# Causal attention: another order of the pipeline's steps around the transposes of the shift

## The diff under test

The positions in CAUSAL_AT are new; the pieces themselves, the tiles, the waits and the step of 62 positions stay. In the stream of TensorE, between the last scores of a batch (position 69) and the transposes of its shift (position 74), there now stand three pieces of other batches that are issued at the same step: the last transposed score (132, which is 8 in the step), norm of the next batch (8) and the third value group (134 and 135, which are 10 and 11). The first projection (13) now stands behind the transposes of the shift and ahead of the fourth value group (138, 139) and v (15). The scores are spaced evenly by three.

```
 CAUSAL_AT = dict(
     step=62,
     center=0,
-    norm=6,
-    low=8,
-    project=[16, 19, 22, 25, 26, 29, 32, 35],
-    v=13,
-    shift=67,
-    keep_shift=69,
-    scores=[21, 24, 27, 29, 33, 36, 39, 44, 45, 48, 51, 53, 58, 59, 63, 65],
-    shifted=[76, 79, 82, 85, 88, 91, 95, 98, 101, 104, 107, 110, 114, 116, 119, 122],
-    values=[98, 99, 109, 110, 121, 122, 133, 134],
-    end=[143, 150, 156, 162, 168, 177])
+    norm=8,
+    low=12,
+    project=[13, 18, 22, 25, 28, 31, 34, 38],
+    v=15,
+    shift=74,
+    keep_shift=75,
+    scores=[24, 27, 30, 33, 36, 39, 42, 45, 48, 51, 54, 57, 60, 63, 66, 69],
+    shifted=[82, 85, 88, 91, 95, 98, 102, 106, 109, 112, 115, 118, 121, 124, 128, 132],
+    values=[105, 106, 116, 117, 134, 135, 138, 139],
+    end=[149, 156, 162, 168, 174, 183])
```

## The program it belongs to

```
x = x + _L0_attn_b_ref(_layernorm(x, axis=-1), Wkqv, bkqv, Wp, bp)   # x: 8 x 256 x 128

def _L0_attn_b_ref(x, Wkqv, bkqv, Wp, bp):          # D = 128, 16 heads
    y = einsum('bnd,hde->bhne', x, Wkqv) + bkqv
    k, q, v = y[..., :D], y[..., D:2*D], y[..., 2*D:]
    A = einsum('bhnd,bhmd->bhnm', q, k) / sqrt(D)
    A = softmax(where(tril, A, -inf))
    sa = einsum('bhnm,bhmd->bnhd', A, v)
    return sa @ Wp + bp
```

## Baseline

| what | before |
|---|---|
| median of 3 runs | 868.3 us (867.88 to 868.59) |
| the profiled execution | 868.77 us, span 867.0 us |
| mean granted TensorE clock | 0.892 |
| TensorE matmul busy over the span | 706.7 us, 82% |
| VectorE busy over the span | 508.7 us, 59% |
| ScalarE busy over the span | 370.0 us, 43% |
| GpSimd busy over the span | 341.1 us, 39% |
| causal stage, 420 to 700 us: TensorE matmul busy | 251.62 us of 280 |

### Profiler output for the unedited kernel

The page is one execution under the profiler, slowest core; times in us unless marked ns, Lnnn a source line. Parts: engine busy times, 40 slices in busy tenths (PEclk is TensorE's granted clock), DMA queues, the critical chain, the costliest instruction groups (busy, mean ns, idle before and its releaser), DMA issues. The chain is left out here.

```text
span 867.0 us, 16849 instructions
## 1 busy us (share of the span) xinstructions
PE 706.7 (82%) x5072; PEld 572.6 (66%) x5073; DVE 508.7 (59%) x1383; ACT 370.0 (43%) x841; POOL 341.1 (39%) x492
## 2 busy tenths in 40 slices
PE   1888888888694999993589998999998545999991
PEld 1666666665393888882476876877786334888881
DVE  3667777776275555554666566665663354555554
ACT  5266666666441333333324544544453312333332
POOL 1555554555024666651012222222222114666640
PEclk9989999998755999997669899999998756999996
DMA  8400000000010111123000000000000101111115
GB/s 298 195 1 1 2 0 0 0 0 1 9 50 19 44 47 42 43 40 109 1 1 3 1 3 2 0 1 1 0 1 1 34 25 24 46 45 45 42 34 155
DMA packets 24192, 29.59 MB, mean 34 GB/s; under 512 B 4177, under 2 KB 20178, under 8 KB 23634
## 3 DMA queue, kind: packets, MB, share of 16 engines
q1 hardware_dynamic: 19026, 18.51, 6.6%
q0 software_dynamic: 5120, 10.50, 4.7%
HBM read 20.47 MB, written 8.39 MB: 33 GB/s over the span
## 5 line engine op out<-in xcount | busy, mean ns | idle before, releaser
L375 POOL TENSOR_SCALAR_AFFINE_SELECT cw_probs<-cw_probs 128x256 f32<-128x256 f32 x128 | 52.2, 409 | 176.3 <-ACT cw_probs L417 175.3
L1305 POOL DMA_INDIRECT y_dram<-m_ys,m_dst_row x80 | 78.7, 984 | 69.5 <-DVE m_ys L1255 69.5
L1216 ACT COPY m_hid_t<-m_ps 128x256 f32<-128x256 f32 x80 | 29.8, 372 | 156.2 <-PE m_ps L1175 156.2
L853 POOL DMA_INDIRECT m_xs<-xn_dram,m_src_row x80 | 77.5, 968 | 45.7 <-issue 20.7
L520 DVE TENSOR_REDUCE a_row_max<-a_ps_s 128x2 f32<-128x512 f32 x128 | 84.8, 685 | 15.9 <-PE a_ps_s L627 14.3
L417 ACT ACTIVATE cw_probs<-c_ps_st 128x512 f32<-128x512 f32 (+1 forms) x128 | 62.6, 492 | 67.7 <-PE c_ps_st L578 63.9
L1183 PEld LDWEIGHTS m_ps<-down_w,m_hid_t 128*128 128x128 f32 x640 | 82.8, 191 | 11.0 <-issue 4.7
L1183 PE MATMUL m_ps<-down_w,m_hid_t 128*128 x640 | 85.1, 276 | 1.3 <-DVE m_hid_t L1247 1.3
L357 POOL TENSOR_TENSOR a_k_st<-a_k_all,consts 96x256 fp32r<-96x256 f32 x128 | 73.7, 611 | 29.2 <-DVE a_k_all L508 29.2
L421 ACT ACTIVATE a_probs<-a_ps_st 128x512 f32<-128x512 f32 x128 | 73.2, 598 | 18.4 <-PE a_ps_st L661 16.8
L1247 DVE COPY m_hid_t<-m_ps 128x256 f32<-128x256 f32 x80 | 34.0, 425 | 57.1 <-PE m_ps L1175 57.1
(11 more groups left out here) (235 smaller groups left out, 1867.4 us busy)
## 6 DMA issues: line engine op xcount, KB each, us to landing
m_y<-y_dram SPq DMA_DIRECT2D x16, 256.0 KB, 5.0
gate_lo<-in_gate_w SPq DMA_DIRECT2D x1, 2048.0 KB, 10.1
up_lo<-in_up_w SPq DMA_DIRECT2D x1, 2048.0 KB, 14.6
down_w<-in_down_w SPq DMA_DIRECT2D x1, 2048.0 KB, 19.0
xn_dram<-m_xn SPq DMA_DIRECT2D x8, 256.0 KB, 2.4
m_xs<-xn_dram,m_src_row POOLq DMA_INDIRECT x80, 2.6
y_dram<-m_ys,m_dst_row POOLq DMA_INDIRECT x80, 2.3
cw_probs<-in_c_wqT SPq DMA_DIRECT2D x1, 1024.0 KB
```

The source lines that it names most:

```text
L375: pool.affine_select(out=diag, in_=diag, compare_op=ALU.is_ge, fill=0.0, base=0, pattern=[[0, 2], [1, P]], channel_multiplier=-1).then_inc ...
L853: pool.indirect_dma_start(out=xs[t % RING][:, :], out_offset=None, in_=xn_dram[:, :], in_offset=bass.IndirectOffsetOnAxis(ap=src_row[:, t: ...
L1305: pool.indirect_dma_start(out=y_dram[:, :], out_offset=bass.IndirectOffsetOnAxis(ap=dst_row[:, t - 2:t - 1], axis=0), in_=ys[(t - 2) % RIN ...
```

## Measured

The edit saved 2.7% of the run time.

The changed kernel takes 843.44 us (842.51 to 844.97, 4 runs) against 868.21 us (867.88 to 868.59, 4 runs): 24.8 us less. The recorded ratio is 0.9727, 95% interval 0.9707 to 0.9746; it isn't the quotient of these two medians, which is 0.9715.

What follows compares the result with a forecast made beforehand. TensorE's in-order stream was taken to set the pace in the causal stage. Shift about 10 us, low part of x 2 us and clock 4 us summed to 16 us less, 852 us; range 845 to 861 us in 8 of 10 cases.

Steps and rivals of the forecast that it cites:

- The wait for the shift and for the low part of x, 12 us: TensorE's waits in the causal stage: covering work saves about 10 us on the shift and 2 us on x low.
- No new wait for the transfer of the shift: Behind the shift, two projections, a value group and v, about 3 us, cover the neg_max transfer, so no new wait.
- The clock, "about half back" of 7 us, counted as 4 us: TensorE's granted clock fell behind some waits, losing some 7 us; about half was expected back, 4 us in the sum.

## Review

### Why the direction was right and the time was not

The prediction was 852 us, 16 us of gain, with 845 us as the lower end; the kernel took 843.4 us against 868.2 us. The covered waits came out as forecast; what was mis-sized is the term for TensorE's clock.

The main cause of the measured outcome has two halves. Over six steady batches the same matmuls went from 182.28 to 164.47 us. 9.1 us of that is idle time of TensorE that is gone, above all the wait of about 1.5 us in each batch for the shift. 8.7 us is shorter busy time, most of it clock: the granted clock is 1.00 where it was 0.96, and the dips of the kernel before are worth about 6.8 us, an estimate from its 4 us windows. With the transposes of the shift put back directly behind the last scores, and all else of the change kept, the kernel took 855.4 us: that alone is 12 of the 24.8 us.

- **The wait for the shift and for the low part of x, 12 us: right, with some luck.** In the whole causal stage TensorE's idle time went from 24.39 to 12.49 us, 11.9 us less. The wait for the shift fell from 11.6 to 1.1 us and that for the low part of x from 2.5 to 0.9 us. With only the last transposed score and norm ahead of the transposes 0.67 us of wait a batch stayed (846.7 us); the third value group covers the rest, with 0.17 us to spare. Two changes that the forecast left out nearly cancel: waits for the row maxima grew by 1.6 us, and those for the transfer shrank by 1.3 us. The longer waits for the maxima are part of why the cover was enough: the last score now starts later against VectorE's work, so that the shift is ready 1.39 us after that score's final product began, where it was 1.88 us in a batch of the kernel before. The three pieces last 1.56 us, which would not have covered 1.88.
- **No new wait for the transfer of the shift: right.** It is waited for once, 1.8 us in the last batch, where no next batch covers it. In the kernel before, moving the transposes of the shift alone, with no more work put behind them, made it slower, 875.4 us, with 10.0 us of waits for the transfer.
- **The clock, "about half back" of 7 us, counted as 4 us: this step failed.** The 7 us are borne out, by the estimate of 6.8 us; the half, for which the prediction gave no reason, is not. All of it came back in the steady batches, where no 4 us window is left below 1.00. Over the whole stage the same 1,856 matmuls took 230.76 us where they had taken 242.26: 11.5 us of busy time, against the 4 us of the sum. Some of this is not clock, and the sum had no term for it: at a clock of 1.00 in both, the six batches had 165.96 us of busy time in a kernel with 16.1 us idle and 162.64 us in the changed one. With 11.9 us of idle time the 11.5 us make the 23.4 us by which the stage became shorter.
- **Why so much of it came back: the prediction tied the dips to the waits alone.** Most of the clock returned even where the waits stayed. With the transposes put back directly behind the last scores, the idle time was 10.70 us in six batches, as before (10.93), and the clock was still 0.99. What mattered beside the wait was the third value group. The kernel before has it between the last scores, close ahead of the wait. With the transposes directly behind the last scores and the third value group ahead of the last four scores, the changed kernel has waits of 1.25 to 1.43 us and a clock of 0.99 (858.1 us). Putting the group back close ahead of the wait there brought the clock to 0.97 and the time to 865.2 us. Taking it away from there in the kernel before raised the clock from 0.96 to 0.98 and brought 861.3 us, though the wait grew to 1.57 us. So the change gained twice by one move: the value group became cover for the wait, and left the place where it helped to bring the clock down. Its place isn't the whole cause, as two of the six waits of the 861.3 us kernel still had a dip behind them, and transposed scores changed places with the group in both runs.
- **What gave next to nothing by itself.** The even spacing of the scores with the transposes directly behind them, the third value group early and the projections late gave 867.0 us against 867.1 us of the kernel before on the same chip: a clock of 1.00, but 16.1 us of idle time. The first projections moved early in the kernel before gave 865.9 us and left the clock at 0.96 in the profiled execution, the slowest of ten.
- **What stays open.** Why a value group beside a wait lowers the clock, and why only behind some of the waits, was not settled: the longest wait of the kernel before, 1.73 us, has no dip behind it, and one of 1.43 us has. Of the 24.8 us, 23.4 lie in the causal stage; its start, at 419.70 and 417.60 us in the two profiles, makes up 2.1 us of the difference of the profiles. Nothing ahead of it changed, and the eight other kernels start it between 417.04 and 419.38 us, so this is scatter.

The Trainium skill says in "TensorE: Matmul & The Clock Gate", section "A second HAM failure mode: psum-queue depth-cycling", that frequent short idles between groups of matmuls can make the clock swing between its two levels. The traces agree in part: the clock did fall to 0.50 behind a wait of 1.49 us, but a kernel with 16.1 us of idle time in short waits in six batches stayed at 1.00. The section "Loop structure matters more than you think" of the same page says that the order of the loop decides whether TensorE keeps its full clock; here another order of the same pieces moved clock and time in both directions, by 7.1 us and 5.3 us (865.2 against 858.1 us, 861.3 against 866.6 us for the kernel before on the same chip).

### What to carry to other kernels

Where an in-order engine waits for a short chain on another engine, put independent work of other batches ahead of the waiting instruction until it lasts as long as the chain, and see whether the chain can be shortened by the order of the work that feeds it. Check that what follows still covers the next hop: with the transposes alone moved, this kernel became slower, 875.4 us. Split a stage's gain into idle time and busy time at an equal number of matmuls: where busy time shrinks, look whether the granted clock rose with it. When the clock falls near a wait, look at what stands beside the wait as well as at its length.

### What the runs showed of the hardware

- The clock did not follow the idle time: 16.13 us in six batches went with 1.00, 9.57 us with 0.96. Two kernels with nearly the same idle time (9.99 and 10.81 us) differ by 5.6 us of busy time through the place of one value group and of the transposed scores that changed places with it.
- A wait's length did not decide whether the clock fell behind it: in one kernel the only dip followed a wait of 1.25 us, while its four waits of 1.43 us had none.
- How much a kernel scatters from run to run varies too. With the value group put beside the wait ten runs took 859.55 to 868.12 us, with the group away from it and a clock of 1.00 ten took 866.13 to 868.92 us; yet the kernel before, which has the group there as well, took 865.26 to 869.02 us in 19 runs. That the dips vary from run to run would fit the first, but is not shown, as one execution of each was profiled.
